# Two chunks through K's first weight tiles together, and the last key sums moved into Q

### What does this kernel compute?

```python
def _L0_attn_ref(x, ln_g, ln_b, Wq, bq, Wk, bk, Wv, bv):     # x is already layer-normed once
    xn = _layernorm(x, ln_g, ln_b)
    q = jnp.einsum('btd,ed->bte', xn, Wq) + bq
    k = jnp.einsum('btd,ed->bte', xn, Wk) + bk
    v = (jnp.einsum('btd,ed->bte', xn, Wv) + bv).reshape(B, T, H, d)
    q = jax.nn.softmax(q.reshape(B, T, H, d), axis=-1)
    k = jax.nn.softmax(k.reshape(B, T, H, d), axis=1)        # over the tokens
    attn = jnp.einsum('bnhd,bnhl->bhdl', k, v)
    y = jnp.einsum('bnhd,bhdl->bnhl', q, attn).reshape(B, T, D)
    return x + y
# then x = x + that, and x = x + ffn(layernorm(x)), a gated MLP with integer weights
```

### Which lines change?

TensorE takes tiles 0 to 3 for chunk 0, then for chunk 1, and then each further tile for both. SyncE issues x0, tile 0, x1, tiles 1 and 2, the transpose of chunk 0, tile 3, the transpose of chunk 1, and then the other tiles with x2, x3 and x4 between and after. The statistics of a chunk are in two halves, between which VectorE does other work, and its sums of weight rows are spread among the splits. The key sums of the second sequence and the last `attend` go into the second column tile of Q's first block; two of the loads of `xt` for Q are issued per chunk instead of one.

```diff
-        for k in range(NDT):
+        def first_rows(c, k):
             w.wait_ge(*e_wlow.at("k", k))
-            w.wait_ge(*d_xt[0].at("turned", 0))
+            w.wait_ge(*d_xt[c].at("turned", c))
             for h in range(2):
                 for a, b in ((0, 0), (0, 1), (1, 0)):
...
-        w.wait_ge(*d_xt[1].at("turned", 1))
-        project("k", 0, 1, xt[:, 1], 0, 2)
-        project("k", 0, 1, xt[:, 1], 1, 3)
+        for c in range(2):
+            for k in range(4):
+                first_rows(c, k)
+        for k in range(4, NDT):
+            for c in range(2):
+                first_rows(c, k)
...
-                if h == 0 and (c + 1) % CPS == 0:
-                    sums_done(c // CPS)
+                if h == 0 and c + 1 == CPS:
+                    sums_done(0)
             if c == NDT + 1:
                 bias_col()
-        attend(NCH - 1)
...
+                    if n == 1 and d == 3:
+                        sums_done(1)
+                        attend(NCH - 1)
...
+        stats(0)
+        stats_var(1)
+        x_low(0)
+        stats_scale(1)
+        key_low(0)
+        key_low(1)
+        x_low(1)
+        key_low(2)
+        key_low(3)
+        key_sum(0)
+        key_sum(1)
+        key_low(4)
+        key_sum(2)
+        key_sum(3)
+        key_low(5)
+        stats_var(2)
+        key_low(6)
+        stats_scale(2)
+        key_sum(4)
+        key_sum(5)
+        x_low(2)
+        key_low(7)
+        stats_var(3)
+        key_sum(6)
+        stats_scale(3)
+        key_sum(7)
+        x_low(3)
+        stats(4)
+        bias_row("k", bk_bc, (6, 7), 0)
+        key_out(1)
+        key_out(0)
+        x_low(4)
+        for c in range(NCH):
+            s = c // CPS
+            if 3 <= c and c + 2 < NCH:
+                stats(c + 2)
+                x_low(c + 2)
+            if 2 <= c:
+                key_out(c)
...
+        inverse_sums(1)
         attend_done(1)
...
         load_x(0)
-        for k in range(NDT):
-            e.dma_start(out=wkst[:, k, :], in_=w_in["k"][k]).then_inc(*d_w[k]("k", k))
-            if k in (1, 3, 5):
-                load_x(k // 2 + 1)
+        load_key_weight(0)
+        load_x(1)
+        load_key_weight(1)
+        load_key_weight(2)
         turn_tokens(0)
+        load_key_weight(3)
         turn_tokens(1)
+        load_key_weight(4)
+        load_key_weight(5)
+        load_x(2)
+        load_key_weight(6)
+        load_key_weight(7)
+        load_x(3)
+        load_x(4)
         turn_tokens(2)
...
+        load_x(5)
         turn_tokens(3)
+        load_x(6)
         for c in range(NCH):
-            if c + 4 < NCH:
+            if 3 <= c and c + 4 < NCH:
                 load_x(c + 4)
...
-            if c >= NCH - 4:
-                load_xt(2 * NCH + c - NCH + 4)
+            if c in (NCH - 4, NCH - 3):
+                for j in range(2):
+                    load_xt(2 * NCH + 2 * (c - NCH + 4) + j)
```

More of the change, by code:

```diff
@@ L413, in tensor @@
                     last = k == NDT - 1 and (a, b) == (1, 0)
-                    i = e.matmul(pb[h], xt[:, 0, a, k, :], wsl[0][:, b, k, hs[h]],
+                    i = e.matmul(pb[2 * c + h], xt[:, c, a, k, :], wsl[0][:, b, k, hs[h]],
                                  start=k == 0 and (a, b) == (0, 0), stop=last, skip_group_check=True)
                     if last:
-                        i.then_inc(*e_proj("k", 0, h))
-        w.wait_ge(*d_xt[1].at("turned", 1))
-        project("k", 0, 1, xt[:, 1], 0, 2)
-        project("k", 0, 1, xt[:, 1], 1, 3)
+                        i.then_inc(*e_proj("k", c, h))
+        for c in range(2):
[4 more added lines that the diff above has]
+                first_rows(c, k)
         w.wait_ge(*d_xt[2].at("turned", 2))
@@ L603, in moments, with stats_var @@
             bst_used[i] = small
-        def stats(c):
+        def stats_var(c):
             s = st[:, c, :]
@@ L613, in stats, with stats_scale @@
                             op0=OP.mult, op1=OP.add).then_inc(*e_stat("var", c))
+        def stats_scale(c):
+            s = st[:, c, :]
             w.wait_ge(*e_root.at(c))
@@ L619, in stats @@
             e.tensor_scalar_add(out=s[:, 10:11], in0=s[:, 6:7], scalar1=1.0).then_inc(*e_stat("scale", c))
+        def stats(c):
+            stats_var(c)
+            stats_scale(c)
         def x_low(c):
@@ L664, in max_row, with key_low, key_sum, key_out @@
             e.tensor_copy(out=mrow[:, s, :], in_=pb[6][0:NDT, 0:128]).then_inc(*e_mcol(s, 2))
-        stats(0)
-        x_low(0)
-        for k in range(2):
+        def key_low(k):
             weight_low("k", 0, k, wkst[:, k, :])
[L671 to L677, removed]
-        for k in range(NDT):
+        def key_sum(k):
             w.wait_ge(*d_w[k].at("k", k))
             weight_sum("k", k, wkst[:, k, :])
[L681 to L688, removed]
+        def key_out(c):
             for h in range(2):
@@ L693, in vector @@
                     w.wait_ge(*e_kmax.at(c - 2))
-                if h == 0 and c == 0:
+                if h == 0 and c == 1:
                     w.wait_ge(*e_bias.at("k", 1))
@@ L725, in shift, with inverse_sums @@
                          in1=m_bc[:, c // CPS, :]).then_inc(*e_kshift(c))
+        def inverse_sums(s):
+            w.wait_ge(*e_small.at("sums", s))
+            e.reciprocal(out=rk[:, s, :], in_=pb[6 if s == 0 else 4][:, 0:NDT]).then_inc(*e_vown("rk", s))
         def attend_done(s):
@@ L773, in vector @@
                     attend_done(c // CPS - 1)
[L774 to L777, removed]
+                if h == 0 and c + 1 == CPS:
+                    inverse_sums(0)
                 if h == 0 and c + 1 < NCH:
@@ L1047, in scalar @@
             weight_high("k", 0, k, wkst[:, k, :])
-            if k == 4:
+            if k == 0:
                 root(1)
+            elif k == 1:
                 normal(1)
-        root(2)
-        normal(2)
+            elif k == 6:
+                root(2)
+                normal(2)
         root(3)
@@ L1418, in piece_store, with load_key_weight @@
                             in_=wb[i][:, 0:7, :]).then_inc(*d_wbs[i](n))
+        def load_key_weight(k):
+            e.dma_start(out=wkst[:, k, :], in_=w_in["k"][k]).then_inc(*d_w[k]("k", k))
         load_x(0)
-        for k in range(NDT):
-            e.dma_start(out=wkst[:, k, :], in_=w_in["k"][k]).then_inc(*d_w[k]("k", k))
-            if k in (1, 3, 5):
-                load_x(k // 2 + 1)
+        load_key_weight(0)
+        load_x(1)
+        load_key_weight(1)
+        load_key_weight(2)
         turn_tokens(0)
+        load_key_weight(3)
         turn_tokens(1)
+        load_key_weight(4)
[5 more added lines that the diff above has]
+        load_x(4)
         turn_tokens(2)
         e.dma_start(out=bk_bc, in_=bk_in.partition_broadcast(128)).then_inc(*d_bias[0]())
+        load_x(5)
         turn_tokens(3)
+        load_x(6)
         for c in range(NCH):
-            if c + 4 < NCH:
+            if 3 <= c and c + 4 < NCH:
                 load_x(c + 4)
```

### What did one profiled run look like?

The page is one execution under the profiler, slowest core; times in us unless marked ns, Lnnn a source line. Parts: engine busy times, 40 slices in busy tenths (PEclk is TensorE's granted clock), DMA queues, the critical chain, the costliest instruction groups (busy, mean ns, idle before and its releaser), DMA issues.

```text
span 2906.9 us, 42541 instructions; the slowest of 8 cores (2890.2 to 2906.9 us)
## 1 busy us (share of the span) xinstructions
PE 2841.8 (98%) x14538; PEld 1322.3 (45%) x14538; DVE 1538.9 (53%) x2272; ACT 916.0 (32%) x1195; POOL 546.0 (19%) x458
## 2 busy tenths in 40 slices
PE   6999999999999999999999999999999999999999
PEld 2444444544444444444444444444444444444444
DVE  5666545433324524664466535663333557777775
ACT  3222211010135444443344424442222323333332
POOL 0111122222111212222223223222222111100100
PEclk9999999999999999999999999999999999999999
DMA  7878689787748887987878888878633454444442
GB/s 195 226 217 235 198 233 268 191 239 188 202 156 218 215 241 230 224 226 206 255 225 209 229 253 224 229 185 248 196 120 120 148 182 148 159 150 145 145 145 94
DMA packets 454580, 575.41 MB, mean 198 GB/s; under 512 B 202048, under 2 KB 343888, under 8 KB 453472
## 3 DMA queue, kind: packets, MB, share of 16 engines
q1 hardware_dynamic: 434528, 503.40, 59.7%
q0 software_dynamic: 19552, 69.28, 8.9%
q10 hardware_dynamic: 288, 0.01, 0.0%
HBM read 348.73 MB, written 196.62 MB: 188 GB/s over the span
## 4 chain that ended last, share of the span: by engine, by line
PE 82%; DMA 6%; DVE 4%; SPq 3%; issue 3%; ACT 2%; POOL 0%; DVEq 0%; ACTq 0%; POOLq 0%
PE pb L540 51%; PE pb L339 17%; PE pb L501 11%; SPq L1573 1%; DMA qc<-s_qT 1%; PE pb L475 1%; PE pb L391 1%; DMA ntr_f<-npr 1%; ACT t L1027 1%; DMA nx<-s_n 1%; ACT hl L1032 1%; DVE kst L696 0%; DMA s_h<-rb 0%; DMA s_wd<-wb 0%; DVE acc L642 0%
## 5 line engine op out<-in xcount | busy, mean ns | idle before, releaser
L540 PE MATMUL pb<-nx,ring 128*128 128x512 bf16 x5376 | 1174.3, 379 | 14.1 <-DMA nx<-s_n 5.3
L540 PEld LDWEIGHTS pb<-nx,ring 128*128 128x128 bf16 x5376 | 521.1, 98 | 636.7 <-issue 21.8
L339 PE MATMUL pb<-w,xt 128*128 128x512 bf16 x3024 | 664.4, 381 | 7.1 <-DMA xt<-hl 7.1
L540 PE MATMUL pb<-wdn,hr 128*128 128x512 bf16 x2688 | 582.3, 380 | 4.7 <-DMA wdn<-s_wd 2.4
L339 PEld LDWEIGHTS pb<-w,xt 128*128 128x128 bf16 x3024 | 294.1, 98 | 363.1 <-issue 16.1
L540 PEld LDWEIGHTS pb<-wdn,hr 128*128 128x128 bf16 x2688 | 262.9, 98 | 324.0 <-issue 7.9
L1185 ACT COPY ps<-pb 128x512 f32<-128x512 f32 x336 | 194.0, 583 | 553.6 <-PE pb L540 552.3
L1335 POOL TENSOR_TENSOR ps<-ps 128x512 f32<-128x512 f32 x112 | 150.8, 1347 | 1025.2 <-ACT ps L1185 1025.2
L501 PE MATMUL pb<-xt,w 128*128 128x512 bf16 x1536 | 335.6, 379 | 0.0
L501 PEld LDWEIGHTS pb<-xt,w 128*128 128x128 bf16 x1536 | 148.9, 98 | 175.7
L1339 POOL TENSOR_TENSOR ps<-ps 128x512 f32<-128x512 f32 x112 | 156.7, 1400 | 343.4 <-ACT ps L1185 341.8
(11 more groups left out here) (96 smaller groups left out, 1961.3 us busy)
## 6 DMA issues: line engine op xcount, KB each, us to landing
ring<-s_wgu SPq DMA_DIRECT2D x96, 896.0 KB, 6.2
s_g<-hf SPq DMA_DIRECT2D x192, 256.0 KB, 7.1
hb<-s_g SPq DMA_DIRECT2D x64, 768.0 KB, 6.0
x<-x SPq DMA_DIRECT2D x64, 512.0 KB, 6.8
xt<-s_xT SPq DMA_DIRECT2D x64, 512.0 KB, 8.1
nx<-s_n SPq DMA_DIRECT2D x28, 1024.0 KB, 15.3
s_wgu<-wb SPq DMA_DIRECT2D x24, 896.0 KB, 5.9
s_xT<-xt POOLq DMA_DIRECT2D x32, 512.0 KB, 4.6
```

The source lines that it names most:

```text
L339: i = e.matmul(pb[bank], tile[:, a, k, :], wsl[slot][:, b, k, hs[h]], start=k == 0 and (a, b) == (0, 0), stop=last, skip_group_check=True)
L540: i = e.matmul(bank, lhsT, rhs, start=m in OPENS and n == 0, stop=n == len(pairs) - 1, skip_group_check=True)
```

### What were the times without the change?

| | |
|---|---|
| median of 3 runs | 2927.76 us |
| profiled execution, its own time | 2908.47 us |
| its span on the slowest core | 2906.9 us |
| spans of the 8 cores | 2890.2 to 2906.9 us |
| TensorE busy | 2841.8 us, 98% |
| VectorE busy | 1538.9 us, 53% |
| ScalarE busy | 916.0 us, 32% |
| GpSimd busy | 546.0 us, 19% |
| granted TensorE clock, mean of cores | 0.996 to 0.998 |

### What was predicted before the run?

TensorE, busy 98% of the span, was taken as the bound, so only idle and slow-clock stretches count. 10 to 11 us kept at the start of K plus some 7 at V's end made 17 to 18 us: 2910 us, range 2899 to 2922.

### Faster or slower?

The edit hardly moved the run time (-0.44%).

| | before | after | ratio, 95% interval |
|---|---|---|---|
| median of all 10 executions each | 2922.38 us | 2913.53 us | 0.9956 [0.9937, 0.9976] |
| a second comparison, on the chip of the last experiments | 2921.99 us | see below | 0.9937 [0.9902, 0.9972] |

The ratios leave out executions in which the cores of a die were disturbed; of the second comparison's seven executions of the kernel after only two are undisturbed (2894.96 and 2900.95 us), so its median is of no use. The gain is 12.9 us by the first ratio (0.0044 × 2922), between 7 and 18, and 18.4 us by the second, between 8 and 29.

The account below looks back on a forecast made before the run.

Parts of the forecast that it names:

- The start of K: First chunks of K: chunk 4 could start 12 us earlier, plus 2 us without slow-clock restart; 10 to 11 us kept.
- The first step: Start of K: transpose put after three weight tiles, first transposed chunk landing near 19 to 20 us instead of 26.88.
- The failed term: Start of K: weights pace the interleaved first two chunks, ending at about 43 us; chunk 2 with bias near 56.
- The pace of VectorE: K pass: statistics take 21.0 us per two chunks against TensorE's 20.7; chain moves forward only some 10 us.
- The end of V: V's end: column sums, last half chunk and last product, moved into Q, save some 7 us.
- The idle terms: End of V: TensorE idle 2.2 us before the column sums and 0.9 at the last product, both saved in Q.
- All inputs are ready: Q: the work moved there from V's end finds its inputs ready, saving some 7 us of idle, clock and sums.
- let the gain pass through it: Phases after Q: bound by TensorE, they should pass on the 17 to 18 us saved.
- The other side: K pass: transposes collide with weight loads, short waits each drop the clock, nothing is left: 2932 us; no separate chance given.

Follow-up runs that it names:

- the last experiments: Start of K with early loads of xt, against the kernel before (2907.87 and 2902.78 us); kernels before and after rerun unchanged: 0.9937 [0.9902, 0.9972].

### Why was the prediction right, and where its terms were not?

Places in the kernel are compared by the start of TensorE's operations in the traces, as the mean of the eight cores: the key maxima (their first transpose comes after chunk 17 of K), K's end (that of the second sequence), and the first matmul of the MLP.

**The main cause.** The kernel is faster because TensorE no longer stands and restarts at half clock at two places, and the larger of them is the change from V to Q: with only that part of the change the kernel took 0.9958 of the time of before (12.2 us, 7.9 to 16.9), with only the new start of K 0.9982 (5.2 us, 2.0 to 8.2). At the MLP's first matmul the two are 10.9 and 7.7 us ahead, and both together 16.5 to 17.3.

**The total and its sum.** Forecast were 2910 us and 17 to 18 us saved. Measured were 2913.53 us and a gain of 12.9 us (7 to 18), in a second comparison 18.4 (8 to 29). Ahead of the MLP 17 us are there, as forecast; but that sum came out by luck, by two errors of opposite sign.

**The start of K was taken too high.** The forecast had chunk 4 start 14 us sooner in effect and 10 to 11 us kept. Kept at K's end were 6.4 us (378.3 to 371.9, means of two traces each). The first step held: the first transpose came 7.4 us sooner, at 19.3 us against an estimate of 19 to 20. The failed term is the next, "weights then pace the interleaved first two chunks, which end at about 43 us": the chunks ended at about 48. On one core tile 4 was issued at 21.99 us and landed at 30.5, and VectorE began to split the last tile only at 44.3, behind the split of chunk 2. So only 1.2 of the 7.4 us were left at the first bias product (54.5 before, 53.3 after). The weights came late because SyncE issues in the order written and stood at the transpose of chunk 0 until 15.87 us: tiles 3 to 7 went out at 17.9 to 26.6 us, where before all eight had gone by some 10 us; the last tile was split at 44.4 us in the mean of the cores, before at 31.5.

What K won beside the 1.2 us is the wait at chunk 4, 4.8 us in the mean of the cores (3.6 in a second trace), with its restart. That wait went because the statistics of chunk 4 begin at 51.9 us instead of 64.6: its load no longer stands behind the transpose of chunk 3 (issued at 26.6 us instead of 57.9; VectorE had waited 2.5 us for it), and VectorE takes them ahead of the bias of the first chunks. No run separates these two. The gain also needs two chunks' work under the arrival of the weights: with all else in the new order, but chunk 0 taken through all eight tiles before chunk 1, the first bias product came at 62.4 us and the key maxima at 224.7, as before the change (224.4), against 216.5. A part of the miss lies in the reading: the forecast took its 78.57 us from the slowest core, where the mean of the eight was 76.8.

**The pace of VectorE took little of it.** The forecast let its chain of statistics keep 3 to 4 of 14 us. Chunk 4 began at 76.8 us before, and at 70.6 after (72 matmuls of 0.216 us from the second half of chunk 2, at 55.1); with nine matmuls at half clock behind the wait, about 1.9 us, that makes 8.1, and 7.9 were there at the key maxima. Only 0.7 us more went by K's end (7.2; in the second pair of traces 6.6 and 5.7). Its chain moved forward by 8.1 us, the statistics of chunk 5 from 74.6 to 66.5 (the forecast had 10), and VectorE did wait for the store of the first key chunk, 2.0 us in the mean, as forecast. What that chain would have left of a larger gain no run shows; it moved by as much as TensorE did.

**The end of V was taken too low, and for too few reasons.** The forecast had 7 us from idle time, half clock and the sums; from K's end to the MLP the change saves 10.4 us (723.6 to 713.2). The idle terms, 2.2 and 0.9 us, were read from the slowest core, which had the least of these waits: TensorE stood 6.5 us there in the mean of the eight cores (4.6 on that one), and 0.2 us in the kernel after. "All inputs are ready" was true only by a part of the change that the sum left out, the earlier loads of `xt`. Before, SyncE issued the last of them behind stores of MLP weight pieces, which wait for VectorE, and seven of eight cores waited 2.2 to 3.8 us for it in Q. Every combination was run:

| K end to MLP, us | loads late | loads early |
|---|---|---|
| sums and last product at V's end | 723.6 (722.7 with the new start of K) | 720.3 |
| sums and last product in Q | 726.6 | 713.2 |

The loads alone are worth 2.4 to 3.3 us, the moved work alone costs 3 to 4, and both save 10.4. The moved work alone brings Q's first matmul forward, and it then waits 11 us for the load and restarts at half clock; loads alone leave TensorE waiting, 4.65 us on one core, for VectorE, which stands at a late weight piece. With the new kernel's loads of `xt` back at one a chunk, its time could not be told from that of before (1.0001 [0.9990, 1.0012]), and its MLP began at 1098.0 us instead of 1084.6.

**No loss in the MLP shows.** The forecast let the gain pass through it. In one pair of traces the MLP took 4.7 us longer, in a second pair 2.0 less, and one core of the kernel before took 1204.7 and 1219.8 us in two executions. Over 21 executions of the kernel before and 4 and 7 of the others the mean span of the cores fell by 11.3 us with the end of V alone, whose MLP began 10.9 us earlier, and by 6.4 with the start of K alone, 7.7 us earlier. Why the time fell by 12.9 us in one comparison and 18.4 in the other is open; both intervals hold 17.

**The other side.** Transposes that collide with weight loads and make K a row of short waits did not come: from 60 us to K's end the waits for transposed chunks fell from 6.6 to 2.1 us in the mean of the cores (5.7 to 2.6 in the second traces). Without the one at chunk 4 they were 1.8 and 2.1 before, so they did not grow by more than 0.5 us.

The Trainium skill, "DMA: Bandwidth & Descriptors", in "Queues, rings and completion order", states that on each DMA engine the descriptors are consumed in the order of the ring. The traces agree: the first transpose was issued at 14.14 us behind eight tiles and four chunks and ended TensorE's wait 12.7 us later; behind three tiles and two chunks it took 4.6 us from 15.87.

The Trainium skill, "TensorE: Matmul & The Clock Gate", in "Wait — 56ns, not 53.3ns?", puts matmuls of 512 columns 426.7 ns apart at 1.2 GHz and 215.7 at 2.4. The traces agree with both: at the start of K the weight loads, one to a matmul, begin at 20.84 and 21.27 us, 0.43 us apart, and later 744 matmuls take 160.74 us, 216 ns each. At the start the granted clock is no guide: it reads 1.00 from 20 to 25 us on that core, where the spacing is that of 1.2 GHz.

### What carries over to other kernels?

When work moves out of a stage's end, look at what the next stage's first operation needs, and at which instructions stand ahead of its load in the issuing queue; here the load was issued at 737.8 us, 1.2 us before V ended, and TensorE had its data 12.9 us after the issue. Ask the same of a transpose put ahead of loads: whatever is written behind it waits for its input too. An early start is worth only what it does until the next thing that all must wait for: give TensorE a second chunk while the weights arrive, or the early transpose buys nothing. With eight cores, compare where each stands at operations that both kernels have, and take a second trace before a difference of 4 us in a stage is given a cause. Read the terms of a forecast from all cores: the slowest one had the shortest waits at the end of V.

### What did the runs show of the hardware that was not expected?

- The same MLP code on the same core took 1204.7 and 1219.8 us, and the mean of eight cores 1208.3 and 1212.4, while the stages ahead of it ended within 0.1 us of each other in the mean (1101.9 both times).
- A wait of 11.71 us cost more than itself: the granted clock was 0.50 in the last 5 us of it and 0.67 in the 5 us after, and the 36 matmuls that follow took 9.21 us against 7.93.
- The last column sums, 16 records of one column, took 3.54 us in a stretch where the granted clock was 0.50 and 1.84 us between full matmuls at 1.00.
